# Second mixture: up products as three single passes over rounded halves

### What does this kernel compute?

```python
def _moe(tokens, router_w, w1, b1, w2, b2):
    logits = tokens.astype(jnp.float32) @ router_w.astype(jnp.float32).T
    probs = jax.nn.softmax(logits, axis=-1)
    rw, re = jax.lax.top_k(probs, TOP_K)
    if TOP_K > 1:
        rw = rw / jnp.maximum(rw.sum(-1, keepdims=True), 1e-12)
    ...
    combine = jnp.zeros((N, E), tokens.dtype).at[jnp.arange(N)[:, None], re].set(rw)
    out = tokens
    for e in range(E):
        h = jax.nn.gelu(tokens @ w1[e] + b1[e], approximate=False)
        y = h @ w2[e] + b2[e]
        out = out + combine[:, e:e + 1] * y
    return out
...
x = x + _L1_ffn_ref(_layernorm(x, axis=-1), L1_ffn_router_w, L1_ffn_w1, L1_ffn_b1, L1_ffn_w2, L1_ffn_b2)
```

### What does the change do?

The second mixture is called with the default `halves=True`. Its W1 (128 x 1024) is split once, at the start of the stage, into a rounded high half (a copy by ScalarE into the type fp32r) and a low half (the difference, by VectorE). For each sequence the transposed z (128 x 512) is split in the same way: ScalarE's copy comes right behind its copy of zF out of PSUM, VectorE's subtraction right ahead of its first operation of the router. Each up product is then three matmuls of fp32r operands, accumulated in PSUM, in place of one call on float32 operands, which the trace shows as two matmuls.

```diff
                     mixture(nc, res, X, "m1_", {k: res["L1_" + k] for k in ("Wg", "W1", "b1", "W2", "b2")},
-                            [P], ACT.Gelu, "probs", (ALU.max, 1e-12), None, True, True, halves=False)
+                            [P], ACT.Gelu, "probs", (ALU.max, 1e-12), None, True, True)
```

### What did one profiled run look like?

How to read it: one execution, slowest core, us unless ns; L and a number is a source line. 1 busy time by engine, 2 the same in 40 slices (tenths; PEclk the granted TensorE clock), 3 DMA queues, 4 the chain that set the end, 5 groups by cost and what they waited for, 6 DMA issues and landing times. The chain is left out here.

```text
span 4550.2 us, 82234 instructions
## 1 busy us (share of the span) xinstructions
PE 4196.1 (92%) x27879; PEld 3473.1 (76%) x27879; DVE 2355.1 (52%) x9019; ACT 1970.7 (43%) x6195; POOL 308.4 (7%) x513
## 2 busy tenths in 40 slices
PE   8899998878899999999999889998777699999999
PEld 5588885556668889999999756676444488888888
DVE  3355546867743334444444345555555555555555
ACT  1144443444422235555555435556566533333332
POOL 1000000011100000000000000000222100000000
PEclk9999999999999999999999779999899899999999
DMA  5000000000000000000000000000000000000000
GB/s 160 0 1 0 0 1 0 0 1 0 0 1 0 0 1 2 2 1 2 2 1 2 1 1 0 0 0 1 1 0 0 1 6 5 5 5 3 4 5 8
DMA packets 31663, 25.00 MB, mean 5 GB/s; under 512 B 4250, under 2 KB 28882, under 8 KB 30932
## 3 DMA queue, kind: packets, MB, share of 16 engines
q1 hardware_dynamic: 30052, 20.94, 1.5%
q10 hardware_dynamic: 1392, 1.38, 0.1%
HBM read 18.12 MB, written 4.19 MB: 5 GB/s over the span
## 5 line engine op out<-in xcount | busy, mean ns | idle before, releaser
L706 PEld LDWEIGHTS psum<-r_L_W,m_hF 128*128 128x128 f32 (+1 forms) x6144 | 762.9, 191 | 110.5 <-issue 46.6
L706 PE MATMUL psum<-r_L_W,m_hF 128*128 128x128 f32 (+1 forms) x6144 | 774.1, 276 | 12.3 <-ACT m_hF L767 12.3
L1684 PE MATMUL psum<-l_hz,r_W_hhT 128*128 128x16 f32 (+2 forms) x4096 | 585.6, 278 | 7.5 <-DVE l_hz L1899 7.4
L1684 PEld LDWEIGHTS psum<-l_hz,r_W_hhT 128*128 128x128 f32 x4096 | 525.9, 194 | 15.6 <-DVE l_hz L1899 12.1
L762 ACT ACTIVATE m_gate<-psum 128x512 f32<-128x512 f32 (+1 forms) x384 | 229.3, 597 | 619.8 <-PE psum L193 618.3
L865 DVE SCALAR_TENSOR_TENSOR m_acc<-psum,m_c,m_acc 128x128 f32<-128x128 f32 x1344 | 378.6, 345 | 176.3 <-PE psum L706 168.9
L193 PE MATMUL psum<-m_z_high,m_W_high 128*128 128x512 f32 (+1 forms) x1024 | 437.9, 428 | 30.0 <-DVE m_W_low L833 15.1
L811 DVE TENSOR_TENSOR m_hF<-psum,m_gate 128x512 f32<-128x512 f32 (+1 forms) x384 | 262.5, 689 | 388.4 <-ACT m_gate L762 385.0
L193 PE MATMUL psum<-m_z_high,m_W_low 128*128 128x512 f32 (+1 forms) x1024 | 405.6, 396 | 0.0
L193 PE MATMUL psum<-m_z_low,m_W_high 128*128 128x512 f32 (+1 forms) x1024 | 405.4, 396 | 0.0
L767 ACT ACTIVATE m_hF<-psum,r_L_b 128x512 f32<-128x512 f32 x384 | 252.2, 687 | 333.8 <-PE psum L193 213.7
(11 more groups left out here) (337 smaller groups left out, 7189.6 us busy)
## 6 DMA issues: line engine op xcount, KB each, us to landing
r_X<-in_x SPq DMA_DIRECT2D x16, 256.0 KB, 4.3
out_x<-r_X SPq DMA_DIRECT2D x16, 256.0 KB, 2.2
r_L_W<-in_L_w1T SPq DMA_DIRECT2D x1, 1364.0 KB
r_L_W<-in_L_w3T SPq DMA_DIRECT2D x1, 1364.0 KB
r_adj_t<-in_adj_t ACTq DMA_DIRECT2D x1, 1024.0 KB, 6.3
r_L_W<-in_L_w2T SPq DMA_DIRECT2D x8, 128.0 KB
r_WihT<-in_WihT SPq DMA_DIRECT2D x1, 1024.0 KB
r_WhhT<-in_WhhT SPq DMA_DIRECT2D x1, 1024.0 KB
```

Of the source, the lines that this page charges most:

```text
L706: ins = pe.matmul(Y[e % 2][:, t * P:(t + 1) * P], hF[e % 2 * C + j][0:size, t * P:(t + 1) * P], w["W2"][0:size, e, j, :], start=(j == 0), ...
L1684: return pe.matmul(gate(par, n, c0, c0 + wide), res["W_hhT"][:, ORDER[n] * D:(ORDER[n] + 1) * D], hz[:, t % 2, h0:h0 + wide], start=False, ...
```

### How fast was the old version?

| | |
|---|---|
| median of three runs | 4553.38 us (4551.76 to 4555.18) |
| profiled execution | 4552.11 us, span 4550.2 us |
| TensorE matmul busy, whole span | 4196.1 us (92%) |
| VectorE busy, whole span | 2355.1 us (52%) |
| ScalarE busy, whole span | 1970.7 us (43%) |
| second mixture: float32 up products, first and last start | 948.8 and 1260.6 us |
| in 1040 to 1080 us: TensorE, VectorE, ScalarE busy | 35.75, 30.78, 18.75 of 40 us |

### What happened to the run time?

Change in run time: -0.21%.

The kernel takes 4544.75 us (median of 14 runs, 4540.97 to 4545.99) against 4553.37 us before in the same comparison (14 runs, 4551.76 to 4558.31). The ratio is 0.9979 with a 95% interval of 0.9972 to 0.9986, which is 6 to 13 us less; the two medians alone give 0.9981. The profiled execution took 4545.79 us, its span is 4544.0 us. The 14 runs line up by their mean granted TensorE clock (4540.97 and 4540.99 us at 0.971, 4542.91 to 4544.88 at 0.970, 4545.06 to 4545.99 at 0.969, the traced one among these), so the traced pair differs by 6.3 us and not by the medians' 8.6.

A forecast was written before the change was run, and what follows sets the result against it. The prediction took TensorE as busiest (35.75 of every 40 us), waiting three times a sequence for VectorE or ScalarE. Its terms, -7 - 0.9 + 2, gave about -6 us: 4547 us, range 4540 to 4553.

The forecast's parts named there:

- within 0.2%: Whole kernel: time within 0.2% of before, chance 0.67; faster by over 0.2% had 0.27, slower by over 0.2% 0.06.
- A rounded product saves 0.13 us: Second mixture's up products: 0.86 us becomes about 0.73, for 128 products 16.6 us if all reached the end.
- Three savings of eight are kept, and 0.1 us more through the exponential: Each second-mixture sequence: about three savings plus some 0.1 us from an earlier exponential, near 0.45 us, 7 us over 15.
- The forecast's waits, for the combine weights and for the transposes of z: TensorE waits, 11.4 and 6.9 us over 14 sequences: a shorter product ahead of them only lengthens the wait.
- The subtraction for z fits a gap of VectorE, so it costs a sequence nothing: Ahead of the router's chain: VectorE's 128x512 subtraction, some 0.69 us, should fit where VectorE idles 0.67 us.
- The idle 0.67 us: VectorE's idle time waiting for TensorE near the router's chain, where the subtraction for z should fit.
- The strongest way to the other side: If the subtraction misses its gap, weights come 0.69 us later per sequence, 11 us over 16: 4559 us; no chance given.
- The last sequence gives 0.9 us: Last sequence of the second mixture, which routes nothing: a saving of 0.9 us.
- The start costs 2 us: Before the first product: low halves of z and weights, about three times 0.69, less what shorter first products return: 2 us.

### Why was the prediction right?

Forecast were 4547 us, 4540 to 4553, and most likely within 0.2%; measured were 4544.75 us, 8.6 us less than before. That is 0.19% by the medians and 0.21% by the ratio of the runs, so on the border of what was called most likely. The main cause of the gain is the shorter up products of four of the eight experts, those that stand on the chain from one sequence's routing to the next: with rounded halves in experts 0, 1, 3 and 4 alone a sequence took 19.22 us, exactly as with the whole change, against 19.83 us before. The gain stayed small because the other four products end in waits of TensorE: with rounded halves in experts 2, 5, 6 and 7 alone a sequence took 19.88 us, as with no rounded product at all. The start of the stage took back 3.5 us more.

- *A rounded product saves 0.13 us.* Too small: it saves 0.16 us. The forecast compared only the distance from the up product's start to the down products' start (0.86 us against half of 1.46). That distance became 0.78 us, and the one from the down products to the next up product went from 0.89 to 0.81 us, so a whole expert went from 1.75 to 1.59 us. This is a mis-sized term. The Trainium skill, FP8 and Floating Point Precision, section TensorE Precision Notes, says that true FP32 takes four passes through the array; the trace comes near that, as rounded passes start 0.23 us apart and the float32 product took 0.86 us, 3.7 times as long, until the down products.
- *Three savings of eight are kept, and 0.1 us more through the exponential.* The mechanism held, the size didn't: the exponential starts 0.16 us sooner, one full saving, because ScalarE's table load stands behind the activation of expert 4. So four savings count, 0.61 us a sequence and not 0.45. The forecast's waits, for the combine weights and for the transposes of z, took the savings of experts 7 and 2. A third wait, for the activated rows behind the two table loads, took those of 5 and 6; the forecast had these two among the lost ones too, but put them all down to the end of the router's chain.
- *The subtraction for z fits a gap of VectorE, so it costs a sequence nothing.* The price was right: with all splits made and the float32 products kept, a sequence took 19.88 us, 0.04 us more than before. The reason was not. The idle 0.67 us stood behind the router's first operations on VectorE, and these did come later: with that kernel the logits' difference started 2.59 us behind the logits, not 1.99. It cost nothing because the exponential, which needs the difference, waits longer still for ScalarE's table load and started 3.95 us behind the logits, as before. The forecast had no such slack in it. The strongest way to the other side, 0.69 us a sequence and 4559 us in all, didn't come about.
- *The last sequence gives 0.9 us.* It gave 1.29 us, eight times 0.16: the same mis-sized product.
- *The start costs 2 us.* It cost 3.51 us. The low halves hold up the first product as forecast; with them made earlier 2.4 us came back. The remaining 1.1 us is the granted clock. In the kernel before it rose from 0.5 to 1.0 about 3.2 us behind the first product, with the change about 8.4 us behind it (8.6 with the low halves made earlier), so that more products ran at 1.2 GHz: the eight small products for the bias took 2.07 us with the low halves made earlier, and 1.15 us in the kernel before. The forecast had no such term.

The terms that were too small (8.39 us won in the sequences between start and end, 1.29 at the end) and the one that was too cheap (3.51) nearly cancel: the sum is -6.17 us for the traced pair, and -6 was forecast. That the sum came out so close is luck: the errors happen to have opposite signs. The medians are 8.6 us apart, 2.3 more than the traced pair's 6.3, because the traced execution after was 1.0 us above its median and the one before 1.3 us below.

### What carries over to other kernels?

When the busiest engine gets faster in a repeated piece, count its repetitions between two waits: a saving counts if the piece leads to what the chain waits for next, and is lost if the piece only runs beside that chain. Doing the change in one half of the pieces and then in the other half shows which is which, and a kernel with the added work alone shows what it costs. Work that fits an idle stretch of its engine can still delay what stands behind it; whether that costs anything depends on what the chain waits for next. Here a one-time cost at the start held up TensorE's first product by 2.04 us, and made while VectorE waited for the logits it held up nothing, so such work belongs in a wait of its own engine.

### What did the runs show of the hardware?

- In all five traces with the splits TensorE's granted clock rose later at the start of the stage than in the trace before. With the low halves made early the first up product stood as early as before (949.66 and 949.04 us), and still the clock rose at about 958.2 us and not 952.2. The rounded products are not needed for it: with the splits made and the float32 products kept, the first product stood at 950.49 us and the clock rose at about 962.3. The experiments don't say whether the late rise comes from the order of the work or from chance; each kernel has one trace.
- A change of ScalarE's table costs 1.28 us and no more than 0.03 us beside it here: the activation ahead of it ends at 1043.64, the load starts at 1043.66 and the exponential at 1044.95. The Trainium skill, ScalarE: Activation LUTs, section What ACT_TABLE_LOAD costs, has about 1283 ns for the load and some 1380 ns of drain for every switch. The load agrees, the drain doesn't show in this trace, and here the measurement decides.
- With the splits, sequences alternate in length (19.17 and 19.28 us with the change, 19.82 and 19.93 with the splits alone), where all were 19.83 us before. The traces put the 0.1 us between two instructions of VectorE, the reciprocal of the softmax's sum and the addition for an expert behind it: their starts lie 0.37 us apart in one sequence and 0.48 in the next (0.72 once, near the start), where all but the last were 0.37 or 0.38 apart before. Spread over two sequences that is about the 0.04 us that the splits cost each; what holds the addition there isn't shown.
